# Order of two ScalarE writes at the turn from one graph to the next: empty slots' share ahead of the copy of the transposed sums

## The diff under test

In ScalarE's program of a graph, the write of the empty slots' share for the next graph goes ahead of the copy of the previous graph's transposed sums, instead of behind it. The instructions, their operands and their waits are the same.

```diff
                     take_relu(b, 7)
                     if more:
                         set_u(b + 1, 1 - q, 1)
+                    if more:
+                        empty_slots(b + 1, 1 - q, p_next, gi_next, n if gi_next else n + 1)
                     if after:
                         copy_h_t(b - 1)
-                    if more:
-                        empty_slots(b + 1, 1 - q, p_next, gi_next, n if gi_next else n + 1)
                     if known_above(b, 1):
                         normalise(b - 2, q)
```

## What the kernel has to compute

```python
mask = (adj > 0.0).astype(x.dtype)                 # about 30 neighbours of a node
W1a, W1b = (W1[:F], W1[F:])                        # F = 64, H = 192
xj_proj = x @ W1a
diff = x[:, :, None, :] - x[:, None, :, :]
h = relu(xj_proj[:, :, None, :] + diff @ W1b + b1)
hm = einsum('bjkh,bjk->bjh', h, mask)              # sum over the neighbours
deg = sum(mask, axis=-1)
x = layernorm(x + hm @ W2 + deg[..., None] * b2)
```

## The kernel as it stood

| | before |
|---|---|
| median of 3 runs | 1565.73 us (1563.86 to 1566.97) |
| the profiled execution: time, span | 1563.59 us, 1561.8 us |
| granted TensorE clock | 0.996 |
| PE, DVE, ACT, POOL busy | 87%, 86%, 76%, 80% |
| chain that ended last: PE, issue, DVE, ACT, POOL | 33%, 29%, 21%, 12%, 2% |
| of the chain: empty share (L438), copy of the sums (L448) | 2%, 1% |

### Its profile

The page is one execution under the profiler, slowest core; times in us unless marked ns, Lnnn a source line. Parts: engine busy times, 40 slices in busy tenths (PEclk is TensorE's granted clock), DMA queues, the critical chain, the costliest instruction groups (busy, mean ns, idle before and its releaser), DMA issues.

```text
span 1561.8 us, 43519 instructions
## 1 busy us (share of the span) xinstructions
PE 1362.5 (87%) x13263; PEld 1153.6 (74%) x13263; DVE 1342.1 (86%) x2293; ACT 1186.5 (76%) x2402; POOL 1251.3 (80%) x1229
## 2 busy tenths in 40 slices
PE   5888888888888888889889888898988888898887
PEld 3777777777777777777777777777777777777776
DVE  6899888988888898889888889888898888899874
ACT  3777777777777777777778777777777777777776
POOL 2877888878888778887888888788887888878786
PEclk9999999999999999999999999999999999999998
DMA  1000000000000000000000000000000000000000
GB/s 31 7 14 12 15 14 15 7 11 14 15 14 8 12 14 14 14 12 11 10 15 15 14 8 12 13 14 15 15 7 11 14 15 14 8 15 10 8 5 7
DMA packets 52778, 19.46 MB, mean 12 GB/s; under 512 B 36099, under 2 KB 52612, under 8 KB 52612
## 3 DMA queue, kind: packets, MB, share of 16 engines
q1 hardware_dynamic: 52612, 16.94, 4.3%
HBM read 12.73 MB, written 4.19 MB: 11 GB/s over the span
## 4 chain that ended last, share of the span: by engine, by line
PE 33%; issue 29%; DVE 21%; ACT 12%; POOL 2%; DVEq 1%; ACTq 1%; SPq 0%; DMA 0%; POOLq 0%
PE D L934 16%; DVE run L674 10%; ACT relu L414 4%; PE pa L910 3%; ACT D L407 3%; DVE relu L691 3%; PE D L925 3%; PE D L944 2%; ACT empty L438 2%; ACT h_t L448 1%; DVE pick L657 1%; PE pa L894 1%; PE pa L908 1%; DVE degree L593 1%; DVE z L714 1%
## 5 line engine op out<-in xcount | busy, mean ns | idle before, releaser
L934 PE MATMUL D<-uv,pick 128*128 128x192 f16 x8192 | 824.5, 247 | 119.6 <-ACT D L407 91.3
L934 PEld LDWEIGHTS D<-uv,pick 128*128 128x128 bf16 x8192 | 681.1, 99 | 239.6 <-ACT D L407 124.9
L407 ACT ACTIVATE D<-minus_u 128x768 f32<-128x768 f32 x640 | 519.8, 813 | 201.7 <-DVE relu L691 100.9
L674 DVE SCALAR_TENSOR_TENSOR run<-D,run 128x768 f32<-128x768 f32 x512 | 485.5, 948 | 25.2 <-PE D L934 22.0
L414 ACT ACTIVATE relu<-D 128x768 f32<-128x768 f32 x384 | 309.1, 805 | 127.7 <-PE D L934 109.2
L343 POOL TENSOR_TENSOR total<-total,relu 128x384 f32<-128x384 f32 x256 | 282.9, 1126 | 90.8 <-ACT relu L414 85.2
L337 POOL TENSOR_TENSOR total<-relu 128x384 f32<-128x384 f32 x256 | 284.2, 1131 | 88.6 <-DVE relu L691 82.6
L657 DVE TENSOR_SCALAR pick<-slot 128x2048 bf16<-128x2048 bf16 x256 | 240.6, 941 | 0.0
L674 DVE SCALAR_TENSOR_TENSOR run<-D,empty 128x768 f32<-128x768 f32 x128 | 122.4, 957 | 92.4 <-ACT empty L438 68.7
L350 POOL TENSOR_TENSOR half_l<-relu 128x384 f32<-128x384 f32 x128 | 128.0, 1000 | 77.0 <-ACT relu L414 73.9
L345 POOL TENSOR_TENSOR half<-total 128x384 f32<-128x384 f32 x128 | 181.6, 1419 | 10.0
(11 more groups left out here) (144 smaller groups left out, 1790.9 us busy)
## 6 DMA issues: line engine op xcount, KB each, us to landing
adj_in<-in_adj_dram SPq DMA_DIRECT2D x32, 256.0 KB, 2.9
x_in<-in_x_dram SPq DMA_DIRECT2D x32, 128.0 KB, 2.2
out_dram<-y SPq DMA_DIRECT2D x128, 32.0 KB, 1.5
w1a<-in_L_gnn_W_dram SPq DMA_DIRECT2D x1, 48.0 KB
w1b<-in_L_gnn_W_dram SPq DMA_DIRECT2D x1, 48.0 KB
w_top<-in_L_gnn_W_dram SPq DMA_DIRECT2D x1, 24.0 KB
w_low<-in_L_gnn_W_dram SPq DMA_DIRECT2D x1, 24.0 KB
w_uv<-in_L_gnn_b_dram SPq DMA_DIRECT2D x1, 0.8 KB
```

Of the source, the lines that this page charges most:

```text
L407: nc.scalar.activation(D[buffer(c)][:, :, 0:H], minus_u[q][:].unsqueeze(1).to_broadcast([P, CS, H]), ACT.Copy, scale=-1.0).then_inc(u_set, 1)
L674: return nc.vector.scalar_tensor_tensor(out=run[q][:], in0=D[buffer(c)][:, :, 0:H], scalar=0.0, in1=with_, op0=ALU.max, op1=op)
L934: last = pe.matmul(d[:, PER_BANK * k + s, 0:H], one_hot, uv[q][:, t, H:2 * H], start=False, stop=not alone and s == PER_BANK - 1 and t == ...
```

## Measured

About level: a run takes 0.26% more time than it did.

The changed kernel takes 1569.68 us (median of 20 runs, 1567.26 to 1571.92), the kernel before 1565.41 us (20 runs, 1562.26 to 1569.58): ratio 1.0026, 95% interval 1.0019 to 1.0033. It is slower by about 4.3 us. I had forecast 1559.5 us, faster. The profiled execution after has a span of 1567.5 us against 1561.8 us.

A forecast was written before the change was run, and what follows sets the result against it. No engine was taken as full; what counted was how far an earlier sum travels. A gain of 9.6 us less 2 to 3 us gave about 7 us, hence 1559.5 us; range 1550 to 1567 us.

The forecast's parts named there:

- The wait for the empty share shrinks: At graph starts VectorE's first sum idles for this write, 68.7 us in all; swapped, share and sum come 0.26 to 0.36 us earlier.
- The second graph gains nothing: At the second graph's start the earlier sum only lengthens VectorE's 0.19 us wait for TensorE's third chunk; slip costs up to 0.1 us.
- The first graph gains nothing: At the first graph's start VectorE's sum follows at once on its 0.69 us operation on the lanes' slots, so the gain is nothing.
- the whole 0.3 us passes through the pick to the bare chunk: Third and fourth graph's start: VectorE runs without a gap, so the lead reaches chunk 5's setting; 0.15 to 0.2 us counted.
- the term of 9.6 us: Gain at the third and fourth graph's starts over 32 batches: 64 starts by 0.15 us.
- The later copy costs 2 to 3 us through TensorE: Copy ends about 0.35 us later, TensorE's next transposition slips perhaps 0.1 us; 32 starts by 0.05 to 0.1 us counted.
- my rival: Later copy holds TensorE back 0.1 to 0.15 us in 96 starts, earlier sum unused: about 1573 us; chance of slower 0.16.

## Review

### Why the forecast of a gain was wrong

The main cause of the slower time: VectorE's three shifts of the slots (short operations on bf16 tiles in SBUF, once a batch of four graphs, in its second graph) are overtaken more often by an add of GpSimd, and a shift that comes up under such an add ends only after the add has. A shift alone takes 0.28 us, a stalled one 1.1 us. In the kernel before one shift of three was stalled in nearly every batch; in the changed kernel a second one was stalled in 10 of the 27 batches from 3 to 29, at about 1.1 us of the batch's time each, against four batches of the kernel before with a similar stall in its comparison of the lanes. With GpSimd made to wait for two of the shifts, the order before took 1512.59 us and the changed order 1512.87 us: the 4.3 us between them were gone, and with them some 52 us that both had lost to stalls in the shifts and in a pick behind them.

Point by point:

- **The wait for the empty share shrinks: right.** It went from 68.7 to 46.8 us, and the first sum gained 0.27 us on its engine in the third and fourth graph.
- **The second graph gains nothing: right.** VectorE's wait for TensorE's third chunk of slots grew from 0.19 to 0.39 us.
- **The first graph gains nothing, as VectorE's sum follows at once on another operation: the result right, the reading half right.** In odd batches it does follow at once. In even ones the sum waits over 1 us for TensorE (the row below is of the kernel before). Either way the empty slots' share isn't what it waits for. The distances of VectorE's later sums from its first are the same in both kernels within 0.01 us.

```profile
891.73 0.96 DVE L674 SCALAR_TENSOR_TENSOR run<-D,empty 128x768 f32<-128x768 f32 x1 [1.13 <-PE D L934]
```

- **In the third and fourth graph the whole 0.3 us passes through the pick to the bare chunk (the one that VectorE takes outside its running sum), and 0.15 to 0.2 us of it are won: wrong. This step failed.** I took the pick's length from its row as fixed. It grew by just the lead, from 1.27 to 1.53 us in the third graph and from 1.40 to 1.67 us in the fourth, because its end is tied to the end of a GpSimd add: 0.55 us behind it in the third graph and 1.08 us in the fourth, in both kernels. With GpSimd's adds left out the fourth graph's pick took 1.22 and 1.21 us and the lead reached the bare chunk, but in the third graph TensorE, which works there without a gap, then took it up. Batches without a collision took 46.46 us before and 46.44 us after where even, 48.64 and 48.53 us where odd: the term of 9.6 us for 64 such starts is about nil.
- **The later copy costs 2 to 3 us through TensorE, and if it holds TensorE back at more starts it makes the kernel slower (my rival): not borne out.** The transposition stands 0.05 us behind the copy's end and slipped by about 0.05 us, but even batches without a collision didn't lengthen, neither with the change (46.44 us) nor with the copy late and the sum not early (46.37 us), and with GpSimd held the two orders were equal within 0.3 us. The sign was the one of my rival, the mechanism was not: it had the sign by luck. Its price was mis-added as well: 96 starts at 0.1 to 0.15 us are 9.6 to 14.4 us, which gives 1575 to 1580 us and not 1573 us.
- **Missing altogether: the race.** The trace before shows it. The row of the shifts had a mean of 551 ns with 0.0 us idle before it, for an operation whose shortest is 0.27 us. A mean at twice the shortest, on an engine that waits for nothing, was here a stall inside the operation.

On the stall itself: a shift of 0.28 us takes 1.08 to 1.12 us when GpSimd's 1.0 us add got ahead of it, and with that add held until two shifts are done no shift takes more than 0.70 us. The other way round, an add that starts 0.20 to 0.25 us behind the first shift, while the second runs, takes about 1.13 us. VectorE's sums out of PSUM aren't lengthened: 0.96 us at 820.95 with GpSimd's adds beside it. The Trainium skill, page "SBUF — State Buffer", section "SBUF: two separate sides", says that VectorE and GpSimd have a pair of ports in common which is an exclusive lock, for GpSimd's operations and for those of VectorE that run in a 2-port mode or, against a GpSimd operation that reads SBUF, have two inputs there: the one that starts first has it for its whole length and the other "fully blocks". The stalled shifts agree with it. Which mode a shift ran in, no trace here shows.

What stays open: why the changed order has more of these collisions. VectorE's first shift comes 0.05 to 0.07 us late in the batches that collide, and that comes from TensorE, whose wait ahead of chunk 0 of the second graph, behind a branch and with nothing to wait for, is 0.30 to 0.33 us there instead of mostly 0.24 to 0.29 us. TensorE's own program is the same in both kernels, and with GpSimd held the order before shows 0.30 to 0.33 us as well. The change made only at the turn to the second graph brought no loss (ratio 0.9993), and only at the other three turns 8 collisions and a time that doesn't stand clear of the kernel before (1.0008, interval 0.9996 to 1.002); with the copy late and the sum not early it was 1.0016. What the lead would be worth in time with GpSimd's adds out of the way stays open too. A place of its own for the transposition, to free it from the copy, wasn't tried.

### What to carry to other kernels

Before counting on an operation of fixed length, compare the mean of its row with its minimum, on VectorE against GpSimd's timeline above all: an earlier start is worth nothing if the next operation on the engine ends with another engine's. Where two engines meet within 0.2 us of each other, as here, a reordering elsewhere can move the time by more than its own effect (here 4.3 us against about nothing); take the race away with a wait first (here two lines, 1564.53 to 1512.59 us), and then judge the reordering.

### What the runs showed of the hardware

- The order of arrival decides in steps: with GpSimd's add 0.18 us or more behind the first of three shifts one shift stalls, with 0.16 us or less two do (0.17 us went either way), and the batch is 1.1 us longer. Held to 0.8 us behind it, none does.
- GpSimd held back by 0.72 us cost nothing that shows and took 3.3% off the time: an even batch fell from 46.46 to 44.86 us, 0.8 us of it in the shifts (1.49 to 0.69 us) and 0.8 us in a later pick on bf16 tiles (1.49 to 0.69 us) whose own collision with GpSimd the hold undid as well.
- A VectorE pick on bf16 tiles that starts under a GpSimd add ended at a fixed distance from the add's end (0.55 us for a pick made from one tile, 1.08 us for one made from two), so starting it 0.26 us earlier made it 0.26 us longer.
- TensorE's wait behind a branch with nothing to wait for varies between 0.23 and 0.33 us from one batch to the next with the same program, enough to tip such a race.
